# Local attention: another order of GpSimd's work within a tile's step

## What was changed

On GpSimd, `clamp` and `norms` (the power) of a tile stand at the head of the step, which is directly behind the addition of queries of the step before. The addition of keys, the copy of x and the scaling of keys follow. No operation, buffer, lag or wait is added or taken away, and the other engines' programs are the same.

```diff
         def step(n, b, t, there):
+            if there(POW_LAG):
+                clamp(*back(n, t, POW_LAG))
+                norms(*back(n, t, POW_LAG))
             if there(KADD_LAG):
                 add_keys(*back(n, t, KADD_LAG))
-            if there(POW_LAG):
-                clamp(*back(n, t, POW_LAG))
             if there(H_LAG):
                 copy_h(n, b, t)
-            if there(POW_LAG):
-                norms(*back(n, t, POW_LAG))
             if there(KADD_LAG):
                 scale_keys(*back(n, t, KADD_LAG))
             if there(QADD_LAG):
                 add_queries(*back(n, t, QADD_LAG))
```

## What the kernel has to compute

```python
qkv = shift_token(x) @ wqkv                  # 8 heads of 64
q = l2norm(q) * qs;  k = l2norm(k) * ksc     # t / max(|t|, 1e-12)
q, k = rotary_xpos(q, k)                     # t * cos * scale + rotate_half(t) * sin * scale
sim  = q @ k^T * 8                           # a window of 64 sees itself and the one before
attn = softmax(where(mask, -max, sim))
x = x + (attn @ v) @ wo
```

## The kernel as it stood

| | |
|---|---|
| measured, median of 3 | 1141.86 us |
| the profiled execution: its own time, and its span | 1142.56 us, 1140.8 us |
| busy: PE, DVE, ACT, POOL | 91%, 79%, 68%, 52% |
| 500 to 540 us, in the first layer's attention: PE, DVE, ACT, POOL busy of 40.00 us | 38.89, 38.96, 37.40, 38.30 us |
| bias of two neighbouring tiles (L1553) starts at | 647.29 and 655.41 us |
| power (L1115), 64 times: min, median, max | 2924, 2927, 3097 ns |
| division (L1565), 128 times, two to a tile: min, median, max | 677, 693, 1771 ns |

### Its profile

How to read it: one execution, slowest core, us unless ns; L and a number is a source line. 1 busy time by engine, 2 the same in 40 slices (tenths; PEclk the granted TensorE clock), 3 DMA queues, 4 the chain that set the end, 5 groups by cost and what they waited for, 6 DMA issues and landing times.

```text
span 1140.8 us, 28265 instructions
## 1 busy us (share of the span) xinstructions
PE 1037.9 (91%) x8896; PEld 626.0 (55%) x8896; DVE 898.2 (79%) x1416; ACT 781.0 (68%) x2012; POOL 590.4 (52%) x541
## 2 busy tenths in 40 slices
PE   4799999999998887999999979996999999997995
PEld 2445454554553334766666665433666666666442
DVE  1658778787786667999999975656899999995785
ACT  2565666666655547999999983225999999996344
POOL 4001111011011177999999962107999999993222
PEclk8899999999999998999999999998999999999998
DMA  6000000000000010111111111001111111110001
GB/s 178 1 10 2 10 11 0 10 0 10 10 0 1 2 47 14 36 34 32 33 32 33 31 28 41 1 0 47 30 30 37 28 37 28 37 28 20 0 28 47
DMA packets 62067, 28.63 MB, mean 25 GB/s; under 512 B 41099, under 2 KB 52149, under 8 KB 62005
## 3 DMA queue, kind: packets, MB, share of 16 engines
q1 hardware_dynamic: 62004, 27.86, 11.4%
HBM read 8.82 MB, written 2.10 MB: 10 GB/s over the span
## 4 chain that ended last, share of the span: by engine, by line
PE 39%; DVE 29%; issue 18%; ACT 8%; DMA 2%; POOL 2%; DVEq 1%; SPq 1%; ACTq 0%; POOLq 0%
DVE b_probs L1565 10%; PE ps_b L1347 6%; PE ps_a L412 5%; DVE b_ss L1539 5%; PE ps_a L391 5%; PE ps_a L415 4%; ACT b_probs L1443 4%; DVE b_rc L1534 4%; PE ps_a L402 4%; PE ps_b L1356 4%; DVE a_nmax L712 3%; PE ps_a L378 2%; PE ps_b L1199 2%; PE ps_a L369 2%; ACT a_probs L600 2%
## 5 line engine op out<-in xcount | busy, mean ns | idle before, releaser
L1443 ACT ACTIVATE b_probs<-ps_b,b_bias,b_rn 128x128 f32<-128x128 f32 x512 | 226.6, 463 | 22.7 <-DVE b_bias L1553 22.7
L712 DVE TENSOR_REDUCE a_nmax<-ps_a 128x2 fp32r<-128x1024 f32 x128 | 156.1, 1220 | 84.3 <-PE ps_a L391 70.1
L600 ACT ACTIVATE a_probs<-ps_a 128x512 f32<-128x512 f32 x256 | 144.8, 600 | 98.2 <-PE ps_a L402 96.9
L1115 POOL TENSOR_TENSOR b_rn<-b_rn,b_mhalf 128x16 f32<-128x16 f32 x64 | 188.0, 2938 | 0.7 <-POOL b_rn L1110 0.7
L282 POOL TENSOR_TENSOR a_og<-a_outs,a_rden 128x512 f32<-128x512 f32 x16 | 20.5, 1279 | 245.1 <-DVE a_rden L759 245.1
L1565 DVE TENSOR_TENSOR b_probs<-b_probs,b_rden 128x512 f32<-128x512 f32 x128 | 141.4, 1145 | 2.2
L1199 PE MATMUL ps_b<-b_wqkv,b_hT 128*128 128x512 f32 x256 | 125.3, 613 | 4.3 <-DVE b_rs L1532 4.3
L402 PE MATMUL ps_a<-a_qT,a_kT 97*128 97x512 f32 x256 | 108.4, 464 | 4.1 <-ACT a_probs L600 2.8
L1443 ACT ACTIVATION_READ_ACCUMULATOR b_probs<-ps_b,b_bias,b_rn 128x1 f32 x512 | 106.8, 209 | 0.0
L1121 POOL TENSOR_TENSOR b_qk<-b_rc,b_rs 128x512 f32<-128x512 f32 x64 | 81.5, 1273 | 47.7 <-DVE b_rs L1532 46.6
L391 PE MATMUL ps_a<-a_kT,a_qT 96*128 96x512 f32 x256 | 91.8, 440 | 9.8 <-DVE a_nmax L712 8.3
(11 more groups left out here) (122 smaller groups left out, 2250.1 us busy)
## 6 DMA issues: line engine op xcount, KB each, us to landing
b_vmix<-b_v SPq DMA_DIRECT2D x128, 128.0 KB, 2.3
a_qT<-a_nmax SPq DMA_DIRECT2D x256, 0.5 KB, 2.0
a_xstage<-in_x SPq DMA_DIRECT2D x8, 256.0 KB, 2.9
out_x<-xtok SPq DMA_DIRECT2D x8, 256.0 KB, 2.3
b_wqkv<-in_wqkv SPq DMA_DIRECT2D x2, 768.0 KB, 5.5
c_w<-in_w SPq DMA_DIRECT2D x2, 341.0 KB
b_xpos<-in_xpos SPq DMA_DIRECT2D x1, 512.0 KB, 7.3
b_wo<-in_lwo SPq DMA_DIRECT2D x2, 256.0 KB, 5.6
```

The source lines that it names most:

```text
L600: act.activation(probs[:, h // G, h % G, t, :], ps[:, ST_BANK + i % NST, :], ACT.Exp, scale=SM_SCALE).then_inc(exp_ready.sem, 1)
L712: dve.tensor_reduce(nmax[:, h, 2 * half:2 * half + 2], ps[:, S_BANK:S_BANK + 2, :], AX_X, ALU.max, negate=True).then_inc(max_ready.sem, 1)
L1115: pool.tensor_tensor(rn[:, t, :], rn[:, t, :], mhalf[:], ALU.pow).then_inc(rn_link.sem, 1)
L1443: act.activation(probs[:, t % 2, e, :], ps[:, S_BANK + r, a * P:(a + 1) * P], ACT.Exp, scale=rn[:, t, h:h + 1], bias=bias[:, t % 2, e:e + ...
```

## Forecast, written ahead of the run

No single engine was taken to bound the about 8.1 us tile: VectorE never idles, GpSimd hardly waits, a ring is nearly as long. A 28 us loss less some 3 us gained gave 1167 us, range 1133 to 1196.

## Timing with the edit

The edit cost 2.5% of the run time.

The changed kernel takes 1170.47 us (median of 6 runs, 1166.2 to 1173.5) against 1140.54 us (median of 6) for the kernel before on the same chip: a ratio of 1.0252, interval 1.0234 to 1.027, so 29.9 us more. The profiled execution has a span of 1171.7 us, where the one before had 1140.8.

The account below looks back on a forecast made before the run.

Parts of the forecast that it names:

- The collision that the change removes: VectorE's two divisions beside GpSimd's addition of keys: 2.38 us, expected 1.29 us once apart, giving VectorE back 1.09 us per tile.
- That this is worth little: Freed VectorE time mostly lost as the maxima wait for the scores: at best some 0.1 us x 64 = 6 us.
- new collision: Moved addition of keys meets VectorE's bias: if the addition comes first, bias and exponentials wait about 1.1 us.
- the ring of maxima, bias, exponentials, copies and scores: Attention's steady state: this ring is nearly as long as the tile's about 8.1 us; no single engine sets the pace.
- How many tiles lose, and how much each loses: Addition of keys 0.06 us ahead of the bias; four in ten of 64 tiles lose 1.1 us each: 28 us.
- the step from clamp to power: On GpSimd, from the clamp's start to the power's start: taken as 0.88 us.
- the sum: GpSimd, from addition of queries at 642.02: 1.23 to clamp, 0.88 to power, 3.10 through it; addition of keys at 647.23.
- The case for the other side: Bias always first or not held up; freed VectorE shortens the ring by 0.1 us a tile, for 1135 us.

## Afterwards

### Why the prediction was right in its sum and wrong in one step

The main cause of the slower kernel is that the bias of the exponentials, a multiplication of 128x8 numbers on VectorE, waits for GpSimd's addition of keys, which the new order puts just ahead of it. Both read two operands from SBUF, the memory that holds all of the kernel's tiles but TensorE's results, which lie in PSUM; and they do not run at the same time. Before, the bias took 0.16 us; after, 0.73 us in a typical tile, and the waits add up to 30.8 us in 54 of 64 tiles, where the span grew by 30.9. Two runs show it. With the new order kept and the bias reading one operand from PSUM instead (scores times zero, so that the maxima are not subtracted), the kernel took 1138.09 us, and the bias 0.16 us even in 11 tiles in which the addition started 0.45 to 0.80 us ahead of it; with the same kind of instruction and both operands from SBUF, the kernel took 1169.9 us.

- **The collision that the change removes** was read rightly. The two divisions of a tile took 2.38 us while the addition of keys ran beside them, and were expected to take 1.29; they take 1.32. The addition itself fell from a mean of 1.54 to 1.27 us.
- **That this is worth little** was right. The prediction expected the maxima behind the divisions to wait for the scores instead, and they do, 0.96 us in each tile. With the new collision taken away by the PSUM operand, the change gains 2.9 us (ratio 0.9975, 0.996 to 0.999); 3 us had been put down.
- **The new collision, its place and its victim**, were right: the addition moves onto the bias, which stands on the ring of maxima, bias, exponentials, copies and scores.
- **How many tiles lose, and how much each loses, was the step that failed.** The prediction put the addition's start 0.06 us ahead of the bias, within 5.21 us of the addition of queries, and let four tiles in ten lose 1.1 us each: 28 us. In the trace the addition starts 4.85 us behind the addition of queries and 0.57 us ahead of the bias; 54 of 64 tiles lose, at about 0.57 us each, since a bias that comes 0.57 us behind the addition's start is held only for the rest of its 1.27 us and ends 0.02 to 0.03 us behind it. The two errors cancelled, 28 us against 30.8: that 1167 us was predicted and 1170.47 measured is luck.
- **The term that was mis-sized** is the step from clamp to power. It was taken as 0.88 us, from a clamp that ran beside a division; after the change it is 0.44 us, with a clamp of 0.25 us. Of the 0.36 us by which the addition came earlier than the sum, this makes 0.44 and the other two terms, 1.26 us to the clamp for 1.23 and 3.15 through the power for 3.10, take back 0.08. The other 0.15 us of the lead is the bias, which started 5.42 us behind the addition of queries where it had been 5.27.
- **Why nearly all tiles lose** can be read from the two traces. In the run with the PSUM operand the bias starts at 516.01 and the addition at 516.04, nearly a tie, as predicted; there the divisions start (511.99) ahead of the clamp (512.09), and the clamp takes 0.70 us. In the changed kernel a delayed bias ends its exponentials later, the reciprocal ahead of the divisions waits 0.20 us for them, and the clamp (510.83) is there before the divisions (510.97) and takes 0.25 us. So the power and the addition come earlier against the addition of queries, and the next bias loses as well. A tile that loses makes the next one lose. The start of the first layer agrees: both kernels come to an addition 0.47 us ahead of the bias there (462.36 and 462.83, 458.87 and 459.34), the one with the PSUM operand drifts to the tie within four tiles, and in the other the addition stays 0.47 to 0.60 us ahead until the layer's last two tiles. No run took this feedback apart by itself; it is a reading of rows.
- **The case for the other side**, that so small an operation is not held up, is answered by the trace: 0.16 us of work waited 0.57 us. That the bias would always come first is answered by the 54 tiles.
- **That the keys' way to TensorE had become too long** is ruled out as the cause. In the whole trace TensorE sat idle 33.5 us for the scaled keys before the change and 9.9 after it: their scaling starts 6.31 us behind the addition of queries, where it was 6.88. With the addition put about 0.25 us later the kernel took 1183.22 us and the bias 0.96 us, while TensorE's wait for the keys stayed at 9.5 us; with it put about 0.6 us later, behind the bias, 1158.39 us, although GpSimd then was the engine that set the pace, at 8.37 us a tile.

The Trainium skill states in "SBUF — State Buffer", section "Who interferes with whom", that a VectorE instruction with two SBUF inputs contends with a GpSimd instruction that reads SBUF, and not with one that only writes it. The trace agrees on both: 0.73 us beside the addition of keys, and 0.16 us beside a write of zeros on GpSimd, in the run that put one ahead of the addition (bias at 510.83, write from 510.50 to 511.13).

### What to carry to other kernels

When an operation of GpSimd that reads SBUF is moved, list every VectorE operation with two SBUF operands that it leaves and that it meets. What counts is not how long these are, but whether they stand on the ring that sets the pace: 1.06 us a tile freed on the divisions gave 2.9 us in the whole kernel, and 0.57 us a tile of waiting on a 0.16 us operation cost about 30. Where such an operation can take one operand from PSUM, the collision can go without a change of order: the bias did not collide here once it did. The run that shows this left the subtraction of the maxima out; one that keeps it, with maxima or norms in PSUM, was not made.

### What the runs showed of the hardware that was not expected

A GpSimd instruction's span in the profile need not be the time for which it keeps VectorE out. In the kernel before, the power, with two operands from SBUF, has a span of 2.93 us, and the bias ran inside it at full speed, as the timeline of all engines shows:

```profile
499.14 2.93 POOL L1115 TENSOR_TENSOR b_rn<-b_rn,b_mhalf 128x16 f32<-128x16 f32 x1
...
500.70 0.16 DVE L1553 TENSOR_TENSOR b_bias<-b_nmax,b_rn 128x8 f32<-128x8 f32 x1
```

In 59 of the 64 tiles of that kernel the bias starts inside a power, 1.34 to 2.29 us behind its start, and the longest bias of all is 0.168 us. In the changed kernel the addition of 128x512 kept the bias out until its end. GpSimd's clamp of 128x16 numbers showed both faces: 0.25 us in the 54 tiles of the changed kernel where it started ahead of the division, 0.69 to 0.73 us in the 59 tiles of the kernel before where the division was there first. Spans on GpSimd are rough in the profile, so the power's is the weaker of these readings.
